# One wait per step for GpSimd in a gather-and-scatter expert loop

### What is the reference?

```python
x = hidden_states.reshape(-1, 256)                      # 1024 tokens
probs = jax.nn.softmax(x @ gate_w.T, axis=-1)           # 64 experts
topk_w, topk_idx = jax.lax.top_k(probs, 6)
topk_w = topk_w / jnp.sum(topk_w, axis=-1, keepdims=True)
combine = jnp.sum(jax.nn.one_hot(topk_idx, 64) * topk_w[..., None], axis=1)
h = jax.nn.silu(jnp.einsum('th,eih->tei', x, experts_w1))    # inner width 176
y = jnp.einsum('tei,ehi->teh', h, experts_w2)
routed_out = jnp.einsum('teh,te->th', y, combine)
```

### Which lines change?

The three semaphores that VectorE raised in a step (`s_idn` for the indices, `s_dest`, `s_yw`) become one, `s_step`, which counts three per step. GpSimd waits once per step, for all three of step t, then scatters step t and then gathers step t+4; the gather has no wait of its own. `down1(t)` waits for the scaling of step t-2, which used the same bank, where it waited for that of step t-1.

```diff
+        def steps_done(l, k, u, last=False):
+            late = max(0, u + AHEAD + 1 - GRING) if last else 0
+            return l * 3 * E1 + 3 * (k * GRING) + AHEAD + 3 * (u + 1) - late
...
-            def gather(l, k, u):
-                pool.wait_ge(s_idn, l * E1 + k * GRING + u + 1)
-                passed(pool)
+            def gather(u):
                 pool.indirect_dma_start(G[u], None, rows_d,
                                         bass.IndirectOffsetOnAxis(ap=idx_now[u][:, 0:1], axis=0))\
                     .then_inc(s_ga[u], 16)
 
-            def add(l, k, u):
-                pool.wait_ge(s_dest, l * E1 + k * GRING + u + 1)
-                pool.wait_ge(s_yw, l * E1 + k * GRING + u + 2)
+            def put(l, k, u, last=False):
+                pool.wait_ge(s_step, steps_done(l, k, u, last))
                 passed(pool)
...
                 with pool.Fori(0, E1 // GRING - 1) as k:
                     for u in range(GRING):
-                        gather(l, k + (u + AHEAD) // GRING, (u + AHEAD) % GRING)
-                        add(l, k, u)
+                        put(l, k, u)
+                        gather((u + AHEAD) % GRING)
...
             def tile_indices(k, u):
-                dve.tensor_copy(...).then_inc(s_idn, 1)
+                dve.tensor_copy(...).then_inc(s_step, 1)
...
             def down1(l, k, u, first=False, last=False):
                 t = l * E1 + k * GRING + u
                 pe.wait_ge(s_hT, t + 1)
-                pe.wait_ge(s_yw, t + 1)
+                if not (first and u < 2):
+                    pe.wait_ge(s_step, steps_done(l, k, u - 2, last=last and u >= 2))
```

More of the change, by code:

```diff
@@ L260, in flamingo @@
         s_gu1, s_sgu, s_hsh, s_shd, s_shr = (sem(n) for n in ("s_gu1", "s_sgu", "s_hsh", "s_shd", "s_shr"))
-        s_short, s_ids, s_idT, s_second, s_ix, s_idx, s_idn = (sem(n) for n in (
-            "s_short", "s_ids", "s_idT", "s_second", "s_ix", "s_idx", "s_idn"))
+        s_short, s_ids, s_idT, s_second, s_ix, s_idx = (sem(n) for n in (
+            "s_short", "s_ids", "s_idT", "s_second", "s_ix", "s_idx"))
         s_w1 = [sem(f"s_w1_{u}") for u in range(RING)]
@@ L265, in flamingo @@
         s_sc = [sem(f"s_sc{u}") for u in range(RING)]
-        s_sel, s_dest = sem("s_sel"), sem("s_dest")
-        s_tx, s_gT, s_h, s_hT, s_y, s_yw = (sem(n) for n in ("s_tx", "s_gT", "s_h", "s_hT", "s_y", "s_yw"))
+        s_sel, s_step = sem("s_sel"), sem("s_step")
+        s_tx, s_gT, s_h, s_hT, s_y = (sem(n) for n in ("s_tx", "s_gT", "s_h", "s_hT", "s_y"))
         s_passed = sem("s_passed")
@@ L395, in _ @@
             pool.memset(ones[:, :], 1.0).then_inc(s_const, 1)
-            for free in (s_yw,):
-                pool.sem_inc(free, 1)
             pool.sem_inc(s_y, RING)
@@ L548, in _ @@
             with pool.Fori(0, layers) as l:
-                pool.wait_ge(s_idx, l + 1)
+                pool.wait_ge(s_step, l * 3 * E1 + AHEAD)
                 passed(pool)
                 for u in range(AHEAD):
-                    gather(l, 0, u)
+                    gather(u)
                 with pool.Fori(0, E1 // GRING - 1) as k:
                     for u in range(GRING):
-                        gather(l, k + (u + AHEAD) // GRING, (u + AHEAD) % GRING)
-                        add(l, k, u)
+                        put(l, k, u)
+                        gather((u + AHEAD) % GRING)
                 for u in range(GRING):
+                    put(l, E1 // GRING - 1, u, last=True)
                     if u + AHEAD < GRING:
-                        gather(l, E1 // GRING - 1, u + AHEAD)
-                    add(l, E1 // GRING - 1, u)
+                        gather(u + AHEAD)
         @block.scalar
@@ L1059, in tile_indices @@
             def tile_indices(k, u):
-                dve.tensor_copy(idx_now[u][:, :], idx[:, ds(k * GRING + u, 1)]).then_inc(s_idn, 1)
+                dve.tensor_copy(idx_now[u][:, :], idx[:, ds(k * GRING + u, 1)]).then_inc(s_step, 1)
             def weigh(l, k, u, last=False):
@@ L1078, in weigh @@
                 dve.scalar_tensor_tensor(dest[u % RING][:, :], gate_of[:, u % 2, 1:2], G[u][:, ROW - 1:ROW], idx_now[u][:, :],
-                                         ALU.add, ALU.add).then_inc(s_dest, 1)
+                                         ALU.add, ALU.add).then_inc(s_step, 1)
                 dve.wait_ge(s_y, t + 1 + RING)
@@ L1082, in weigh @@
                 dve.tensor_scalar(yw[u % RING][:, :], bank[6 + u % 2][:, 0:D], gate_of[:, u % 2, 0:1], None, ALU.mult)\
-                    .then_inc(s_yw, 1)
+                    .then_inc(s_step, 1)
             def round_of_eight(values, rows, column, tally):
@@ L1460, in up1, with down1 @@
                 last.then_inc(s_h, 1)
-            def down1(l, k, u):
+            def down1(l, k, u, first=False, last=False):
                 t = l * E1 + k * GRING + u
                 pe.wait_ge(s_hT, t + 1)
-                pe.wait_ge(s_yw, t + 1)
+                if not (first and u < 2):
+                    pe.wait_ge(s_step, steps_done(l, k, u - 2, last=last and u >= 2))
                 for c in range(2):
@@ L1485, in step @@
                     if not (first and u == 0):
-                        down1(l, k + (u - 1) // GRING, (u - 1) % GRING)
+                        down1(l, k + (u - 1) // GRING, (u - 1) % GRING, first=first, last=last and u >= 1)
                 for u in range(GRING):
@@ L1494, in _ @@
                     step(E1 // GRING - 1, u, last=True)
-                down1(l, E1 // GRING - 1, GRING - 1)
+                down1(l, E1 // GRING - 1, GRING - 1, last=True)
 def kernel(**inputs):
```

### What does the profiler show before the change?

One profiled execution on the slowest core, in us unless ns is written; L12 is line 12 of the kernel. 1 busy time (PEld: TensorE's weight loads), 2 busy tenths in 40 slices (PEclk: granted clock), 3 DMA queues, 4 the chain that ended last, 5 costly groups with the idle time before them and its releaser, 6 DMA issues.

```text
span 691.4 us, 13337 instructions
## 1 busy us (share of the span) xinstructions
PE 563.5 (82%) x3667; PEld 492.9 (71%) x3667; DVE 410.0 (59%) x1444; ACT 280.9 (41%) x741; POOL 289.0 (42%) x351
## 2 busy tenths in 40 slices
PE   5678999857999999999999969866787888887600
PEld 2566888746999999999999956545676766766500
DVE  4647555555778878887888876623233434443445
ACT  2414353316666667676766622112122222232100
POOL 6023555413424434243433311114656677776600
PEclk9977999978999999999999998997779999999955
DMA  8000742000100101010100010203657677776466
GB/s 287 31 1 23 162 135 80 0 0 1 39 14 27 38 0 38 0 38 0 38 0 1 2 55 10 83 1 92 192 166 209 203 230 226 230 228 217 137 225 207
DMA packets 48701, 63.38 MB, mean 92 GB/s; under 512 B 8203, under 2 KB 35918, under 8 KB 48673
## 3 DMA queue, kind: packets, MB, share of 16 engines
q1 hardware_dynamic: 42400, 47.68, 22.8%
q0 software_dynamic: 6272, 15.35, 7.2%
HBM read 54.24 MB, written 10.85 MB: 94 GB/s over the span
## 4 chain that ended last, share of the span: by engine, by line
PE 60%; DMA 14%; DVE 11%; issue 9%; POOL 3%; ACT 1%; SPq 1%; POOLq 0%; DVEq 0%; ACTq 0%
PE bank L1228 14%; PE bank L1230 12%; PE bank L1229 12%; DMA gu_sb<-rows_d,idx_now 6%; DMA G<-rows_d,idx_now 5%; PE bank L1467 5%; PE bank L1325 4%; PE bank L1458 2%; PE bank L1301 2%; PE bank L1419 2%; PE bank L1449 2%; PE bank L1407 2%; DMA work<-y_d 2%; DVE work L1145 2%; DVE yw L1082 1%
## 5 line engine op out<-in xcount | busy, mean ns | idle before, releaser
L497 POOL TENSOR_SCALAR Pr<-Pr,rs,flag 128x256 f32<-128x256 f32 x128 | 69.8, 555 | 121.2 <-DVE rs L943 121.2
L1082 DVE TENSOR_SCALAR yw<-bank,gate_of 128x256 f32<-128x256 f32 x64 | 31.0, 484 | 96.3 <-PE bank L1467 96.3
L544 POOL DMA_INDIRECT y_d<-yw,dest x64 | 65.3, 1020 | 39.8 <-issue 15.7
L1458 PEld LDWEIGHTS bank<-gT,w_sb 128*88 128x88 f32 x512 | 66.3, 166 | 8.8 <-ACT gT L748 2.9
L1458 PE MATMUL bank<-gT,w_sb 128*88 128x128 f32 x512 | 71.6, 286 | 1.1 <-ACT gT L748 0.9
L1467 PE MATMUL bank<-w_sb,hT 88*128 88x256 f32 x256 | 71.2, 403 | 0.8 <-DVE yw L1082 0.8
L682 ACT ACTIVATE Pr<-Sm,nmx 128x256 f32<-128x256 f32 x128 | 64.3, 506 | 10.2 <-DVE nmx L938 7.0
L752 ACT ACTIVATE hT<-bank 88x256 f32<-88x256 f32 x64 | 24.3, 380 | 96.1 <-PE bank L1458 94.7
L574 ACT ACTIVATE PrTh<-bank 128x512 fp32r<-128x512 f32 x64 | 39.2, 612 | 39.5 <-PE bank L1325 39.5
L935 DVE CUSTOM_DVE_ANT_0 Sm<-bank,maskb 128x256 f32<-128x256 f32 x128 | 49.2, 422 | 8.9 <-PE bank L1230 7.5
L1467 PEld LDWEIGHTS bank<-w_sb,hT 88*128 88x128 f32 x256 | 46.6, 203 | 5.6 <-issue 1.2
(11 more groups left out here) (223 smaller groups left out, 1695.0 us busy)
## 6 DMA issues: line engine op xcount, KB each, us to landing
w_sb<-in_w SPq DMA_DIRECT2D x64, 176.0 KB
w_sb<-in_w SPq DMA_DIRECT2D x64, 160.0 KB
work<-y_d SPq DMA_DIRECT2D x24, 256.0 KB, 4.3
Sb<-score_d SPq DMA_DIRECT2D x8, 512.0 KB, 10.5
wqkv_sb<-in_wqkv SPq DMA_DIRECT2D x8, 384.0 KB, 3.1
w_sb<-in_w SPq DMA_DIRECT2D x9, 256.0 KB, 7.6
wo_sb<-in_wo SPq DMA_DIRECT2D x8, 256.0 KB, 3.1
w_sb<-in_w SPq DMA_DIRECT2D x9, 128.0 KB, 7.0
```

What stands on the lines that cost most here:

```text
L497: pool.tensor_scalar(Pr[:, p, c, :], Pr[:, p, c, :], rs1[:, p, c:c + 1], flag[:, b:b + 1], ALU.mult, ALU.mult).then_inc(s_P, 1)
L544: pool.indirect_dma_start(y_d, bass.IndirectOffsetOnAxis(ap=dest[u % RING][:, 0:1], axis=0), yw[u % RING][:, :], None, bounds_check=K1 * T ...
L1458: last = mm(bank[2 + u % 2][0:IH, i * CAP:(i + 1) * CAP], w1_sb[:, u % RING, c, i * IH:(i + 1) * IH], gT[:, u % 2, c * CAP:(c + 1) * CAP], ...
```

### How long did it take before?

| what | value |
|---|---|
| time, median of 3 runs | 683.51 us (681.31 to 700.92) |
| the profiled execution's own time | 693.22 us, span 691.4 us |
| granted TensorE clock, mean | 0.912 |
| busy share: PE, DVE, ACT, POOL | 82%, 59%, 41%, 42% |
| scatter, `y_d<-yw,dest`, x64 | 65.3 us busy, 1020 ns each |
| gather, `G<-rows_d,idx_now`, in one of its two forms, x32 | 31.3 us busy, 978 ns each |
| expert loop, from the first gather | about 468.9 to 656 us of the span |

### Did it help?

Run time went up by 11.7%.

The changed kernel takes 767.63 us (median of 4 runs, 766.36 to 770.46) against 685.68 us before (median of 4 runs), a ratio of 1.1168 with a 95% interval of 1.1118 to 1.1217: slower by 82 us between the medians. The ratio is that of fast runs alone, so it is not the quotient of the two medians. The forecast was 742 us, within 716 to 770 us.

What follows compares the result with a forecast made beforehand. The prediction took a dependency ring over 2 steps as the bound, 3.75 us a step instead of 2.9: 0.85 x 60 steps, 51 us, plus some 7 us for the lower clock, giving 742 us, range 716 to 770 us.

Steps and rivals of the forecast that it cites:

- landing: From the start of a gather to the use of its rows by the transposes: 4.05 us, or 3.13 us.
- What bounds the loop before: Expert loop before: GpSimd nearly saturated at 2.62 us a step, a dependency ring of 2.73 us a step right behind.
- The ring passes 2 steps: Expert loop: with the gather behind its own step's scatter, the dependency ring passes 2 steps, not 3; 3.75 us a step taken.
- The ring's length: Gather to the gather behind the scatter: 8.19 us with a landing of 4.05 us, 0.9 us less with 3.13.
- The size: Expert loop: 3.75 us a step instead of 2.9, 0.85 x 60 steps, 51 us, and some 7 us more.
- The clock: TensorE waits more, so its lower clock lengthens transposes and down1 in the ring: some 7 us added.
- What the change was to save: GpSimd: one wait taken from the gather, worth at most its gap of 0.30 us.
- The bank wait: down1's finer wait gives almost nothing, because TensorE waits for gathered rows, not for the bank.
- The other side: Rows land early, GpSimd stays the limit, 0.30 us saved 64 times: 664 us; chance 0.05 for faster by over 2%.

### Why was the prediction right in direction and mechanism, and 26 us low?

The main cause is the order of two instructions on GpSimd. The gather of step t+4 used to stand ahead of the scatter of step t; the change puts it behind. The scatter has to wait for the scaled result of its step, and TensorE makes that result only after the transposes of rows gathered two steps further on. So a ring of gather, landing, transposes, second matmul, scaling and scatter now passes 2 steps instead of 3, and a step takes 3.89 us instead of 2.79. With the order alone turned round in the old kernel the time was 767.34 us, as with the whole change; with the whole change but the old order it was 690.88 us, against 690.83 us of the kernel before.

- *What bounds the loop before.* The prediction had GpSimd nearly saturated, at 2.6 us a step, with the ring of 3 steps close behind. This held: with the changed kernel gathering 5 steps ahead instead of 4, the ring passes 3 steps again, GpSimd's pauses are mostly 0.30 us, a step takes 2.64 us, and the kernel takes 691.59 us, the time of before.
- *The ring passes 2 steps.* It held, and the distance scales as it should: with the changed kernel gathering 3, 4 and 5 steps ahead, which puts one, two and three steps in the ring, the traces have 7.96, 3.89 and 2.64 us a step, the last on GpSimd's own limit of 2.60.
- *The ring's length.* It was forecast at about 7.5 us, from a landing between 3.13 and 4.05 us. The trace has a ring of 7.44 us with a landing of 3.29 at the full clock, and of 8.47 (from 522.79 to 531.26) where the second matmul took 1.72 instead of 0.88 us. The Trainium skill, in "DMA: Bandwidth & Descriptors", section "Anatomy of one DMA — SWDGE (gpsimd) path", gives such a DMA about 2.0 us and its bytes at 436 GB/s; for 128 rows of 272 floats (139,264 bytes) that is, as an estimate, 2.3 us. The trace has 3.29 us from the start of the gather's instruction to the use of its rows, 1 us more than that estimate. From the end of the instruction it is 2.31 us, from 556.41 to 558.72, but that leaves out the instruction's own 0.98 us, and the section counts descriptor generation within the 2.0 us; so the nearness of 2.31 to 2.3 confirms nothing.
- *The size, where it missed.* The sum was 0.85 us for 60 steps, and 7 us for the clock: 58 us. The step that failed is the 2.9 us a step taken for the kernel before. It is the whole loop of 187 us divided by 64, with the 11.35 us in it before the first scatter, which no ring touches and which stayed 11.55 us. Between the first and the last scatter the step was 2.79 us, and there are 63 of these. After, it was 3.89, near the forecast (3.75 and, for the clock, some 0.12). So the loss in the loop is 1.11 times 63, 70 us, not 58. Of the 12 us between them, some 7 come from 2.79 in place of 2.9, 3 from 63 steps in place of 60, and the rest from the step after.
- *The rest.* The two profiled runs differ by 74.9 us, of which 70.9 are in the loop and 4.5 ahead of it, where the program is the same. With the order alone turned round the loop started at 468.11 us, as early as before (468.87), and with the new signals and the old order at 471.44, so these 4.5 us are not the order's and lie at least in part in the scatter between runs. The profiled run of before, at 693.22 us, was 7.5 us above its median. Against 690.83 us, the median of 19 later runs of the kernel before, the order alone cost 76.5 us and not 82; some of the 82 us may thus lie in the four runs of before, which spread from 681.31 to 700.92 us, but that is not shown. The measured 767.63 us lies 2.4 us inside the upper end of the forecast range of 716 to 770 us.
- *The clock.* It was lower, as forecast: 0.84 in the loop instead of 0.92, and TensorE's own matmuls took 26 us more. Little of that is in the 82 us by an estimate: where both kernels ran at a granted clock of 1.00, a step took 3.67 us after and 2.62 to 2.67 before, which leaves 63 to 66 of the 70 us to the ring and some 4 to 7 to the clock. That is near the 7 of the forecast, which had no working behind it. An experiment that shows it alone is missing: with extra matmuls in every second step, at a clock of 0.92, the kernel took 760.48 us, 7 us less; with some in each step, 766.73 us; but the extra matmuls stood in the way themselves at some steps.
- *What the change was to save.* The gather's own wait was said to be worth at most its gap of 0.30 us. It was worth nothing: the gap is 0.30 us with the wait and without.
- *The bank wait.* It was forecast to bring almost nothing, and it did: it had cost 0.8 us in the whole loop, and a kernel with it and the old order was at a ratio of 1.0000 (0.9958 to 1.0043).
- *The other side.* That GpSimd might stay the limit and each step save 0.30 us did not come about: GpSimd stood idle for 111 us ahead of the 64 scatters, where before it was 40.

### What carries over to other kernels?

In a loop that several engines run together, a step takes at least the longer of two times: the work of the busiest engine, and the length of each closed ring of waits divided by the number of steps that it passes. Here merging the waits was free as long as each instruction came early enough in its engine's order: 690.88 us with the old order, 691.59 us with the new one and gathers one step further ahead. An instruction that needs nothing of a late result should not stand behind one that does, or it has to be put one step further ahead. Count the steps in the ring before and after a change of order, and take the step that is compared from inside the loop, without its start.

### What did the runs show of the hardware?

- GpSimd left 0.30 us between one indirect DMA and the next, whether the second had a wait of its own that was already met (gathers of the kernel before) or none (gathers after). A step of one gather and one scatter cost 0.97 + 1.02 + 2 x 0.30 us, 2.59 us; where GpSimd was the limit, the traces have 2.60.
- Where GpSimd had to wait for VectorE, the scatter started 0.88 to 0.90 us after the scaling had ended: 547.96 to 548.84 before, with two waits, and 560.65 to 561.55 after, with one. Fewer waits did not shorten this.
- The row of a gather covers 0.97 us, while its rows are used some 3.3 us after its start. The Trainium skill bears on this in "Perfetto Trace Analysis", section "DMA Instruction — SWDGE (GPSIMD)": the profiled end is that of writing descriptors, not of moving data. This trace agrees: the gather's row ends at 556.41, and the transposes wait until 558.72.
- What a row names as the end of a wait can be an instruction that merely ended at that moment: ahead of the scatter at 561.55 it was the `dest` of the following step (561.27 to 561.49).
